# Prefetched operands staged in idle tiles, earlier stores of the last queries, and a new order of projection units

**Trace summary.** One profiled execution on the slowest core, in us unless ns is written; L12 is line 12 of the kernel. 1 busy time (PEld: TensorE's weight loads), 2 busy tenths in 40 slices (PEclk: granted clock), 3 DMA queues, 4 the chain that ended last, 5 costly groups with the idle time before them and its releaser, 6 DMA issues. The chain is left out here.

```text
span 1544.6 us, 18957 instructions
## 1 busy us (share of the span) xinstructions
PE 1391.0 (90%) x6368; PEld 910.9 (59%) x6368; DVE 785.8 (51%) x1235; ACT 586.2 (38%) x855; POOL 577.1 (37%) x248
## 2 busy tenths in 40 slices
PE   7997998879989799997999979999799997999988
PEld 5654577545775456754576545765457664576635
DVE  4464643546444564355643556435564365634653
ACT  4342532425325244253342433424343333433343
POOL 4134530345304453054440543406434154332532
PEclk9999999999999899999999989999899999999989
DMA  6564333433335332444235342353413525133330
GB/s 201 156 204 111 115 96 117 145 107 111 95 124 150 109 102 89 141 131 122 88 99 153 109 130 80 110 157 94 148 63 130 150 81 177 54 127 107 116 130 28
DMA packets 75945, 183.71 MB, mean 119 GB/s; under 512 B 11751, under 2 KB 12007, under 8 KB 67420
## 3 DMA queue, kind: packets, MB, share of 16 engines
q1 hardware_dynamic: 75912, 183.28, 38.3%
HBM read 122.38 MB, written 60.87 MB: 119 GB/s over the span
## 5 line engine op out<-in xcount | busy, mean ns | idle before, releaser
L932 POOL TENSOR_TENSOR probs<-probs 128x2048 f32<-128x2048 f32 x80 | 366.8, 4594 | 483.1 <-PE pv L606 483.0
L1069 DVE TENSOR_REDUCE mx<-sc 128x2 f32<-128x1024 f32 x256 | 313.4, 1224 | 142.5 <-PE sc L551 140.3
L773 ACT ACTIVATE probs<-sc 128x1024 f32<-128x1024 f32 x256 | 246.9, 1024 | 42.0 <-PE sc L567 41.9
L567 PE MATMUL sc<-qst,kst 101*128 101x512 f32 x512 | 175.6, 438 | 29.2 <-DVE qst L1100 14.9
L916 POOL TENSOR_TENSOR wblk<-raw,wblk 128x512 fp32r<-128x512 f32 x92 | 118.6, 1296 | 180.7 <-ACT wblk L717 180.1
L551 PE MATMUL sc<-kst,qst 97*128 97x512 f32 x512 | 169.0, 412 | 2.2 <-DVE mx L1069 1.9
L567 PEld LDWEIGHTS sc<-qst,kst 101*128 101x128 f32 x512 | 82.5, 191 | 142.9 <-ACT probs L773 108.8
L606 PE MATMUL pv<-probs,v_sb 128*32 128x512 f32 x1024 | 139.0, 615 | 0.3 <-ACT probs L773 0.3
L929 POOL TENSOR_TENSOR qk_lo<-q_f,q_hi 128x512 fp32r<-128x512 f32 x32 | 41.2, 1288 | 234.2 <-ACT q_hi L727 222.8
L395 PE MATMUL gb<-ts_s,wk_s 128*128 128x512 f32 x128 | 60.7, 475 | 73.2 <-DVE qk_lo L1059 73.2
L551 PEld LDWEIGHTS sc<-kst,qst 97*128 97x128 f32 x512 | 92.5, 190 | 48.0 <-issue 25.9
(11 more groups left out here) (135 smaller groups left out, 2553.1 us busy)
## 6 DMA issues: line engine op xcount, KB each, us to landing
kst<-qk_rows SPq DMA_DIRECT2D x32, 768.0 KB
qst<-qk_rows SPq DMA_DIRECT2D x32, 768.0 KB
raw<-in_w_blk SPq DMA_DIRECT2D x64, 256.0 KB, 2.6
qk_rows<-q_hi SPq DMA_DIRECT2D x64, 256.0 KB, 2.3
qk_rows<-qk_lo SPq DMA_DIRECT2D x64, 256.0 KB, 2.0
qk_rows<-k_hi SPq DMA_DIRECT2D x64, 256.0 KB, 2.3
ts_s<-wo_parts SPq DMA_DIRECT2D x16, 1024.0 KB, 5.8
raw<-in_Tt SPq DMA_DIRECT2D x32, 256.0 KB, 3.5
```

Source lines behind the costliest of these rows:

```text
L567: mm = pe.matmul(sc[t % 2][:, j], kst[0:K_ALL, slot, h0 + j, cols(c)], qst[0:K_ALL, slot, h0 + j, :], start=True, stop=True)
L773: act.activation(probs[:, t // 2, 2 * (t % 2):2 * (t % 2) + 2], sc[t % 2][:, :, :], ACT.Exp).then_inc(probs_ready, 1)
L932: pool.tensor_tensor(probs[:, c], probs[:, c], probs[:, other], ALU.add).then_inc(ready, 1)
L1069: dve.tensor_reduce(mx[:, c, h0:h0 + 2], sc[t % 2][:, :, :], AX.X, ALU.max).then_inc(red_ready, 1)
```

**Timings so far.**

| | before |
|---|---|
| time, median of 3 runs | 1551.23 us (1543.72 to 1553.76) |
| profiled execution: time / span | 1546.41 us / 1544.6 us |
| TensorE (PE) busy | 1391.0 us, 90% |
| VectorE (DVE) busy | 785.8 us, 51% |
| ScalarE (ACT) busy | 586.2 us, 38% |
| GpSimd (POOL) busy | 577.1 us, 37% |
| mean granted TensorE clock, share of full speed | 0.967 |
| granted clock in 700 to 708 / 708 to 716 / 716 to 726 us | 1.00 / 0.80 / 0.82 |
| PE busy in those three stretches | 7.82 / 0.08 / 9.82 us |
| DMA rate in 656 to 658 / 658 to 660 / 660 to 662 us | 234 / 227 / 269 GB/s |
| `kst` and `qst` fills | 32 each, 768 KB each |
| store of `qk_lo`, issue to landing | 2.0 us |

**Reference program.**

```python
x = x + T[steps - 1] @ x                                   # L0
x = x + x @ weight[subject].T + bias[subject]              # L1
q = ((seq2 + b_self) @ Wq + bq)                            # L2: seq2 = fside, seq1 = x; 16 heads of 32
k = concat([x + b_prev, seq2 + b_self]) @ Wk + bk          # keys of x, and one self key per query
v = concat([x, seq2]) @ Wv + bv
score = [mask(q . k_prev) * SCALE, q . k_self * SCALE]     # softmax over 512 + 1 columns
x = x + (softmax(score) @ v) @ Wo + bo
x = x + x @ W[cat] + b[cat]                                # L3
```

**Modification.** W1 and the sequence of the next element are loaded into `probs` in place of `raw`, once the last group's sums are read. The split W1 goes to `at_s`, the split W3 to the second slots of `kst` and `qst`, whose mask and selector rows are then filled again in every element. The queries of the fourth group are stored ahead of the last two T loads. Self value, query, key and self key now follow each other in that order in the unit numbering, with other releasing semaphores; the last block of the sums comes ahead of the eighth maximum tile; VectorE splits the next group's keys after it has spread the rows, and ScalarE and GpSimd have matching orders. The first element keeps its W1 and sequence in `raw`.

```diff
-U_Q, U_K, U_KSELF, U_VSELF, U_V = (4, 11, 15, 19), (5, 12, 16, 20), (6, 14, 18, 22), (13, 17, 21, 23), (7, 8, 9, 10)
+U_Q, U_K, U_KSELF, U_VSELF, U_V = (4, 12, 16, 20), (5, 13, 17, 21), (6, 14, 18, 22), (11, 15, 19, 23), (7, 8, 9, 10)
...
+        def src_w1(i, m):
+            return raw[:, m] if at_start(i) else probs[:, 1, m]
+
+        def src_seq(i, kc):
+            return raw[:, kc] if at_start(i) else probs[:, 0, kc]
+
+
+        def w1_part(i, m, h):
+            return wblk[:, m % 2, h] if at_start(i) else at_s[:, h, m]
+
+        def w3_part(m, h):
+            return (kst, qst)[h][:, 1, m]
...
                 sp.dma_start(bcol[:, B1], flat(b1[bass.ds(s, 1)])).then_inc(b1_in, 16)
                 for m in range(C):
                     if at_start(i):
-                        load(flat(w1_blk[bass.ds(s, 1), m]), raw_w1(i, m), t_lo, m + 1)
-                    else:
-                        load(flat(w1_blk[bass.ds(s, 1), m]), raw_w1(i, m), w3_lo, C * (i - 1) + m + 1)
+                        sp.wait_ge(t_lo, m + 1)
+                    elif m == 0:
+                        sp.wait_ge(dn_ready, G * i)
+                    sp.dma_start(src_w1(i, m), flat(w1_blk[bass.ds(s, 1), m])).then_inc(w1_in[m], 16)
+
+            def load_seq(i, blocks):
+                for kc in blocks:
+                    if at_start(i):
+                        sp.wait_ge(w1_lo, kc + 1)
+                    sp.dma_start(src_seq(i, kc), flat(seqT[bass.ds(i, 1), kc])).then_inc(seq_in[kc], 16)
...
+
+            def keep_q(i, g):
+                keep(0, g % 2, q_hi, (0, 2), qhi_ready, G * i + g + 1, hi_kept)
+                keep(0, g % 2, qk_lo, (1,), q_split, G * i + g + 1, lo_kept)
...
-                if g == 0 or g == 1 and at_start(i):
+                if g < 2:
                     fill_row(qst, ROW_MASK, s, masks[B:B + 1, :], qst_in[s])
                     sp.dma_start(kst[ROW_LESS:K_ALL, s].bitcast(F32),
                                  picks.rearrange("a (h n) -> a h n", h=HG)).then_inc(kst_in[s], 16)
-                if g < 2:
                     fill_row(kst, ROW_MASK, s, masks[bass.ds(i, 1), :], kst_in[s])
-                keep(0, s, q_hi, (0, 2), qhi_ready, group + 1, hi_kept)
-                keep(0, s, qk_lo, (1,), q_split, group + 1, lo_kept)
+                if g < G - 1:
+                    keep_q(i, g)
                 keep(1, s, k_hi, (0, 1), khi_ready, group + 1, hi_kept)
                 keep(1, s, qk_lo, (2,), k_split, group + 1, lo_kept)
...
                 fill(i, 2)
+                keep_q(i, 3)
                 if not last:
                     for kc in range(2):
...
                 for m in range(C):
-                    used, value = (sq_lo, C * i + m + 1) if last else (x1_lo, C * (i + 1) + m + 1)
+                    if m == C - 1 and not last:
+                        load_w1(i + 1)
+                        load_seq(i + 1, range(C))
+                    used, value = (w3_lo, C * (i - 1) + m + 1) if last else (x1_lo, C * (i + 1) + m + 1)
                     load(flat(w3_blk[bass.ds(c, 1), m]), raw_w3(i, m, last), used, value)
-                if not last:
-                    load_w1(i + 1)
-                for m in range(C):
-                    if m == C - 1 and not last:
-                        load_seq(i + 1, 0)
-                        load_seq(i + 1, 1)
-                    if m == 0:
-                        continue
...
                 chunk(U_Q[g], kc, lambda h: wq_s[:, h, kc, cols(g)], lambda h: ts_s[:, h, kc],
-                      ((x2_part, C * i + 3), (v_ready, C * i + 3), (vself_ready, G * i + 1), (vself_ready, G * i + 2))[g])
+                      ((x2_part, C * i + 3), (v_ready, C * i + 4), (prod_ready, G * i + 2), (prod_ready, G * i + 3))[g])
...
                 chunk(U_KSELF[g], kc, lambda h: wk_s[:, h, kc, cols(g)], lambda h: ts_s[:, h, kc],
-                      ((qhi_ready, G * i + 1), (k_split, G * i + 2), (k_split, G * i + 3), (k_split, G * i + 4))[g])
+                      (qhi_ready, G * i + g + 1))
...
                 chunk(U_VSELF[g], kc, lambda h: wv_s[:, h, kc, cols(g)], lambda h: ts_s[:, h, kc],
-                      ((qhi_ready, G * i + 2), (qhi_ready, G * i + 3), (qhi_ready, G * i + 4), (vself_ready, G * i + 3))[g])
+                      (v_ready, C * i + 3) if g == 0 else (k_split, G * i + g + 1))
...
                     max_tile(g, 5)
+                    beside_next(2 if g == 2 else 1)
+                    max_tile(g, 6)
+                    if g:
+                        sums(g - 1)
+                    else:
+                        beside_next(1)
+                    max_tile(g, 7)
+                    beside_next(5 if g == 2 else 4)
+                    transpose_rows(g)
                     beside_next(2)
-                    max_tile(g, 6)
-                    beside_next(2 if g == 2 else 1)
-                    max_tile(g, 7)
-                    if g:
-                        beside_next(2)
-                        sums(g - 1)
-                    beside_next((4, 1, 2, 1)[g])
-                    transpose_rows(g)
-                    beside_next(2 if g == 2 else 1)
                     prob_tile(g, 0)
                     prob_tile(g, 1)
-                    beside_next((0, 1, 1, 1)[g])
+                    beside_next((0, 1, 2, 1)[g])
                     prob_tile(g, 2)
                     prob_tile(g, 3)
...
                 def w1_block(m):
-                    act.wait_ge(gemm_ready, units(i) - 2 + m + 1)
-                    hi(wblk[:, m % 2, 0], raw_w1(i, m), w1_hi)
+                    if at_start(i):
+                        act.wait_ge(gemm_ready, units(i) - 2 + m + 1)
+                    elif m == 0:
+                        act.wait_ge(gemm_ready, units(i) - C)
+                    act.wait_ge(w1_in[m], 16 * (i + 1))
+                    act.activation(w1_part(i, m, 0), src_w1(i, m), ACT.Copy).then_inc(w1_hi, 1)
 
                 def seq_block(kc):
-                    hi(ts_s[:, 0, kc], raw_seq(i, kc), sq_hi)
+                    act.wait_ge(seq_in[kc], 16 * (i + 1))
+                    act.activation(ts_s[:, 0, kc], src_seq(i, kc), ACT.Copy).then_inc(sq_hi, 1)
...
-                w1_block(0)
                 if at_start(i):
+                    w1_block(0)
                     x1_hi_block(3)
                     w1_block(1)
                     for n in range(C):
...
                         seq_block(n)
                         stage_hi(wk_s[:, 0, n], n, 3, w_hi)
                 else:
-                    w1_block(1)
-                    seq_block(0)
                     for m in range(C):
-                        if m < 2:
-                            w1_block(2 + m)
-                            seq_block(1 + m)
+                        w1_block(m)
+                    for kc in range(C):
+                        seq_block(kc)
+                    for m in range(C):
                         x2_block(m)
                         if m:
                             x2_keep(m - 1)
-                    seq_block(C - 1)
                     x2_keep(C - 1)
...
                 for g in range(G):
                     if g < G - 1:
+                        self_values(i, g)
                         project_q(i, g + 1)
-                        project_k(i, g + 1)
                         if at_start(i) and g == 0:
                             for n in range(C):
                                 hi(at_s[:, 0, n], raw_shared(3, n), w_hi)
...
                         x_hi_block(i + 1, 2)
                         x1_next_block(i + 1, 0)
                         x_hi_block(i + 1, 3)
+                    if g:
+                        reciprocal(i, g - 1)
                     self_weight(i, g)
                     if g < G - 1:
-                        self_values(i, g)
-                    if g:
-                        reciprocal(i, g - 1)
+                        project_k(i, g + 1)
                     spread_rows(i, g)
...
                     if g < G - 1:
                         pool.wait_ge(probs_used, C * group + 4)
                         add_probs(2, 3, rest_ready)
-                        if g < 2:
-                            split_q(i, g + 2)
-                        elif not last:
-                            x_lo_block(i + 1, 2)
                         pool.wait_ge(rest_ready, (G - 1) * i + g + 1)
                         pool.wait_ge(pair_ready, group + 1)
                         add_probs(0, 2, all_ready)
+                        if g < 2:
+                            split_q(i, g + 2)
                         if g == 1 and not last:
                             x_lo_block(i + 1, 0)
                             x_lo_block(i + 1, 1)
                         elif g == 2 and not last:
+                            x_lo_block(i + 1, 2)
                             x_lo_block(i + 1, 3)
...
                     self_argument(i, g)
+                    split_self(i, g)
+                    spread_rows(i, g)
```

(83 more changed lines are left out.)

**Forecast.** TensorE was taken to bound the kernel, busy for 1391.0 of 1544.6 us, so only idle time and slow clock could be won back. 1551 less 104 us of gains plus 34 us charged gave 1481 us, range 1455 to 1515 us.

**Outcome.** The kernel now needs 6.6% less time.

| | before | after |
|---|---|---|
| time, median | 1552.18 us (1543.72 to 1553.76, 4 runs) | 1448.49 us (1446.34 to 1450.96, 4 runs) |
| ratio to before | | 0.9343, 95% interval 0.9303 to 0.9382 |
| profiled execution: time / span | 1546.41 / 1544.6 us | 1450.59 / 1448.5 us |
| TensorE busy | 1391.0 us, 90% | 1374.5 us, 95% |
| span less TensorE busy | 153.6 us | 74.0 us |

The kernel became 103.7 us faster by the medians and 96.1 us by the two spans. Of the 96.1 us, 79.6 us are idle time of TensorE that is gone (153.6 less 74.0) and 16.5 us are busy time (1391.0 less 1374.5) for the same 6368 matmuls. VectorE, ScalarE and GpSimd do the same work as before (785.8, 584.2 and 575.8 us busy).

What follows compares the result with a forecast made beforehand.

Steps and rivals of the forecast that it cites:

- its largest term: Third head group, seven elements prefetching a successor: storing the last queries ahead of T loads removes TensorE's 8.1 us wait, 57 us.
- 14 us for the clock: After the stall in the third group the granted clock was 0.82; without it 2 us an element, 14 us in all.
- 57 + 15 = 72 us: TensorE's key-split waits: 57 us from the long wait, plus 15 of the other 18 us, as self key is ungated.
- The sequence's term: W1 and the sequence get places of their own and can come during the output product: 18 of 21.1 us gained.
- the charge for late fills: Two fills before the next group's first score product, almost no slack: 1.4 us in each of 24 later groups, 34 us.
- The rival to the forecast: Fills 5 us late in 24 later groups, sharing DMA engines with T, x, W: 120 us cost, 1567 us; slower chance 0.03.

**Why the direction was right and the size was not.**

The prediction was 1481 us, with a range of 1455 to 1515 us; the kernel took 1448.49 us, 32.5 us less. The change was faster, as forecast, and its largest term held.

**The main cause is that TensorE's wait for the key split is gone:** it fell by 66.8 us of the 96.1 us between the spans. (The key split is VectorE's making of the low part of the next group's keys.) In the kernel before, one element's last query stores stood in the sync queue behind two T loads that waited for GpSimd, and the key split waited for those stores, so TensorE stood for 7.9 to 8.4 us in each of the seven elements that prefetch another, 57.4 us in all. Two parts of the change each take most of this away. With only these stores moved ahead, the kernel took 1493.68 us, 57.6 us less than the 1551.29 us beside it. With everything but these stores' move, it took 1474.13 us, 77.2 us less, and the long wait was 2.2 to 2.6 us. The move on top of the rest was worth 25.6 us. The predicted 57 us for the wait and 14 us for the clock, 71 us, were measured with the stores moved alone as 45.0 us of waits for the key split and 10.7 us of busy time, since 1.7 us of wait for VectorE stay behind in each element once the DMA is out of the way. The rest of the wait went with the new order: 30.5 us with the stores moved alone, 1.6 us with the stores moved and the new order but W1, W3 and the sequence in their old places (no staging), 8.7 us in the full change. Over the whole change the wait for the key split fell by 66.8 us, where 57 + 15 = 72 us had been forecast.

**The slow clock behind the stall was sized well, but the busy time as a whole agrees by luck.** Forecast were 14 us. In stretches of 5 us around the wait in the kernel before, the columns being the busy us of TensorE, its weight loads, VectorE, ScalarE and GpSimd, then the granted clock, DMA share and rate:

```profile
705.00:710.00 5.00, 2.82 (x13) 1.95 (x11) 3.13 (x7) 0.74 (x2) 4.74 (x3) 1.00 0.06 10
710.00:715.00 5.00, 0.00 (x0) 0.00 (x0) 0.00 (x0) 0.00 (x0) 0.00 (x0) 0.77 0.95 315
715.00:720.00 5.00, 4.08 (x13) 1.60 (x14) 1.01 (x3) 0.50 (x1) 0.00 (x0) 0.54 0.46 152
720.00:725.00 5.00, 5.00 (x23) 3.52 (x22) 3.30 (x7) 2.70 (x5) 0.00 (x0) 1.00 1.04 244
```

TensorE stood until 715.92 us and did 13 matmuls up to 720 us, at close to the lower of the two levels (1.2 GHz), and 23 in the next 5 us at the upper one (2.4 GHz). With the stores moved alone, the same place (670 to 695 us) has 1.00 throughout. The Trainium skill, "TensorE: Matmul & The Clock Gate", section "What's actually happening", says that the throttled state, half of the full rate, is the default and that activity releases the throttle. The rows agree for this stall.

An estimate of what the slow clock cost is TensorE's busy time times (1 - granted clock), added up over stretches of 1 us of a trace. Behind the seven long stalls it is 13.5 us, where 14 us had been forecast. With the stores moved alone, four of the seven shorter waits that are left still have a slow spell behind them, 6.7 us in all, so that the stall's share did not all come back there. Over the whole span the slow clock cost 33.7 us before and 28.0 us after, only 5.7 us less: the changed kernel has new slow spells, as the last section shows. The other 10.8 us of the 16.5 us by which busy time fell are not the clock by this estimate, and no run shows what they are. The sum had nothing for the new spells or for these 10.8 us.

**The sequence's term was right:** 18 us forecast, 18.7 us measured (21.1 to 2.4 us). Taking the staging out of the changed kernel brought 18.4 us of it back.

**The step that failed is the charge for late fills** (the transfers of queries and keys that the next group's first score product needs). It was 1.4 us in each of 24 groups, 34 us. Its own terms, a split 4 us later, a store of two microseconds and seven of transfer, leave 1 to 2 us of slack and not a wait of 1.4 us, so the charge was a guess. Measured were 18.1 us in 19 waits, the longest 2.0 us, 15.9 us less than charged. The split came closer to the next group's first product by 3.2 us (11.8 against 15.0 us), not by 4. The transfer was under-sized: from the issue of the first fill to the product are 8.9 us, for the first of a middle element's three later groups (629.65 less 620.71 us), where x and T are loaded behind the fills, and for the second (658.56 less 649.64 us), where nothing is. In all eight elements the first later group waited (0.8 to 1.8 us) and so did the second (0.6 to 2.0 us), but the third waited in only three of them (0.2 to 1.0 us). The late split is indeed what the 18.1 us come from: with VectorE splitting the keys first again they were 0.3 us. That kernel took 1457.77 us, 9.3 us more, because the waits for row statistics grew by 33.6 us.

**Two gains were left out of the sum.** The wait for the spread rows cost 14.9 us before and 1.2 us after. The likely reason is TensorE's new order, which in three of four groups puts two projection blocks, not one, between the row transposes and the first score product: the wait was 14.9 us with the stores moved alone, and 1.2 us both without the staging and with the key split first on VectorE. No run changed these blocks alone. The waits for split blocks fell by 5.0 us, with the staging: they were 8.7 us with the stores moved alone and 9.0 us without the staging. Against them stands one cost that was left out, 8.6 us more for the row statistics; it came with the new order (3.1 us with the stores moved alone, 11.5 us without the staging). With 1.7 us less for ScalarE's exponentials (11.3 to 9.6 us), the sum missed 13.7 + 5.0 + 1.7 - 8.6 = 11.8 us.

With these terms the spans balance (key split, sequence, busy time, what was left out, fills): 66.8 + 18.7 + 16.5 + 11.8 - 18.1 = 95.7 us, against 96.1 us. Last, the terms were taken from a profiled execution whose time was 1546.41 us, and the medians lie 103.7 us apart, 7.6 us more than the spans; this part is a difference between the executions profiled and the medians, and no term of the sum. The forecast fall was 70 us (1551 less 1481) and the measured one 103.7 us; the 33.7 us between them are 15.9 of the charge, 11.8 of what was left out, 7.6 of that spread, and -1.6 of the other terms with rounding. Those are the key split (5.2 us less than forecast), the busy time (2.5 us more) and the sequence (0.7 us more).

**The rival to the forecast, fills late by 5 us in every group, did not come about:** the longest wait was 2.0 us. Its mechanism, loads that share the DMA engines, is not seen either: in the middle element looked at, the fills took the same 8.9 us with such loads behind them and without.

**What to carry to other kernels.**

In a queue that issues in program order, look at which ready transfers stand behind one whose condition comes late, and put what the critical engine needs next ahead of a prefetch; here that alone was worth 57.6 of 1551.29 us. When two remedies are made for one wait, their gains don't add: the same move of the stores was worth 57.6 us alone and 25.6 us on top of the rest of the change. An order that delays one release in order to advance another needs both in the sum: here 33.6 us of waits for row statistics were saved at the price of 17.8 us of waits for fills.

**What had not been expected.**

The mean granted clock does not follow the total of the waits. The kernel with VectorE splitting the keys first had 88.7 us of idle time and a clock of 0.985 (1365.3 us busy); the changed kernel had 74.0 us and 0.980 (1374.5 us busy); the one without the staging had 90.9 us and 0.972 (1389.9 us busy). Runs of one kernel differ too: with the stores put back, four runs took 1468.06, 1472.39, 1475.88 and 1479.44 us at clocks of 0.978, 0.972, 0.972 and 0.969. Differences of about 10 us between variants here are therefore read from the waits in the traces rather than from busy time.

Short waits can be followed by the slow clock too. Between 250 and 1380 us the changed kernel's trace has seven spells at or near 0.50, and each begins within about 3 us of a first score product that had waited for its fill. After a wait of 0.73 us (product at 483.32 us) the clock was 1.00 up to 486 us, 0.58 in the next microsecond and 0.50 in the two after it, with TensorE busy throughout. The seven spells cost 17.0 us by the estimate above, about as much as the 18.1 us of waits. But twelve of the 19 waits for fills have no spell behind them, one of 1.31 us (977.03 us) among them. By the same estimate the slow clock cost 20.3 us with the stores moved alone and 20.8 us with the keys split first, where no or almost no fill was late, and 28.0, 30.9 and 38.4 us in the changed kernel, with the stores put back and without the staging, where fills were late by 16.4 to 18.1 us. That accounts for 10.4 of the 15.4 us of busy time which the kernel without the staging has over the changed one. These are traces of one execution each; that late fills cause the spells is a reading and not shown, and what decides whether a wait is followed by one stays open.
